# LayerNorm 2 scaled by columns after its transposition, VectorE reordered, and a seven-way threshold search

### Which function is being tuned?

```python
mod = (silu(c) @ wmod).reshape(8, 6, 1, 128)
sa, ca, ga, sb, cb, gb = (mod[:, i] for i in range(6))
ga, gb = sign(ga) * max(|ga|, 0.25), sign(gb) * max(|gb|, 0.25)
h = layernorm(x) * (1 + ca) + sa
x = x + ga * attention(h)             # softmax; averaged with a softmax without key 0
h = layernorm(x) * (1 + cb) + sb
prob = softmax(h @ Ws + bs).T         # (8 experts, 4096 tokens)
vals, routes = top_k(prob, 512)       # for each expert
y = gelu(h[routes] @ W1 + b1) @ W2 + b2
x = x + gb * scatter_add(y * vals, routes)
```

### What was edited?

LayerNorm 2 is transposed as the bare normalised values, and scale (1 + cb) and shift sb are applied per partition in the copy out of PSUM; the rows that are gathered later are still scaled by rows. In the last batch VectorE now makes both halves of those rows after both halves of the normalised values. In the body VectorE's order is new, as the diff shows. The search has three of its six counts taken by ScalarE, as sums of signs, which TensorE turns into counts by a second matmul into the same bank; it takes five rounds for the upper half of the bits and six for the lower, the last of them with three candidates, and is written out without a loop. ScalarE runs one GELU on a column behind the search.

```diff
@@ -67,7 +67,10 @@
 MX = H * T + 2
 
 
-HI_ROUNDS, LO_ROUNDS, UNROLL = 7, 8, 3
+WAYS = ((7, 7, 7, 7, 7), (7, 7, 7, 7, 7, 4))
+STEPS = [[int(np.prod(w[r + 1:])) for r in range(len(w))] for w in WAYS]
+ROUNDS = [(half, r, WAYS[half][r] > 4) for half in range(2) for r in range(len(WAYS[half]))]
+HI_ROUNDS = len(WAYS[0])
 
 
 C_ID, C_BLK, C_LOW, C_IOTA, C_HEAD, C_TILE, C_COL, C_P, C_MASK, C_N = 0, 128, 256, 384, 448, 480, 512, 520, 521, 522
...
             for t in range(TERMS):
                 if K_PART[t] == 0:
                     act.dma_start(slot_rows(k_aug[0], t), k_parts[0][:, :]).then_inc(qk_in[0], 16)
+            act.wait_ge(s["mod_t_done"], 2)
+            nc.scalar.activation(sb_t[:, :], m_bank[:, 2 * B:3 * B], ACT.Copy).then_inc(s["mod_t_read"], 1)
+            nc.scalar.activation(cb_t[:, :], m_bank[:, 3 * B:4 * B], ACT.Copy, bias=1.0).then_inc(s["mod_t_read"], 1)
             act.wait_ge(s["mod_done"], 1)
             nc.scalar.activation(mod_rows, pv_ps[0:B, 0, :].rearrange("b (c d) -> b c d", d=D), ACT.Copy
                                  ).then_inc(s["mod_read"], 1)
...
@@ -525,8 +537,25 @@
             batches(act, body)
             for i in range(2):
                 act.wait_ge(s["h2t_done"], B + i)
-                nc.scalar.activation(h2_t[:, half_cols(i)], h2t_half[i], ACT.Copy).then_inc(s["h2t_ready"], 1)
+                nc.scalar.activation(h2_t[:, half_cols(i)], h2t_half[i], ACT.Identity, bias=sb_t[:, B - 1:B],
+                                     scale=cb_t[:, B - 1:B]).then_inc(s["h2t_ready"], 1)
             router_exp(Batch(B - 1))
+
+            def count_signs(n, half, src):
+
+                act.wait_ge(s["cand_ready"], n + 1)
+                with nc.allow_low_precision(reason="even whole numbers up to 256"):
+                    for j in range(3):
+                        nc.scalar.activation(signed[j], src, ACT.Sign, bias=cand[half][:, 4 + j:5 + j], scale=-1.0,
+                                             accum_out=signs[:, j:j + 1]).then_inc(s["signs_ready"], 1)
+
+            act.wait_ge(s["hi_ready"], 1)
+            for n, (half, r, more) in enumerate(ROUNDS):
+                if half == 1 and r == 0:
+                    act.wait_ge(s["lo_ready"], 1)
+                if more:
+                    count_signs(n, half, (hi16, lo_key)[half])
+            nc.scalar.activation(warm[:, :], cst[:, 0:1], ACT.Gelu_apprx_tanh)
 
 
             def gelu(e, q):
...
@@ -727,6 +756,7 @@
 
             batches(pool, body)
             bl = Batch(B - 1)
+            gate2(bl)
             for i in range(2):
                 at = half_tiles(i)
                 pool.wait_ge(s["aggr2"], T * (B - 1) + (i + 1) * T // 2)
@@ -734,7 +764,6 @@
                 nc.gpsimd.tensor_scalar(ve2[:, at], mv2[:, at, 1], LN_EPS, None, ALU.add).then_inc(s["ve2_done"], 1)
                 pool.wait_ge(s["ve2_done"], B + i)
                 nc.gpsimd.tensor_tensor(rs2[:, at], ve2[:, at], mhalf[:, at], ALU.pow).then_inc(s["rstd2"], 1)
-            gate2(bl)
 
 
             for i in range(2):
...
@@ -874,10 +903,13 @@
                                         bv_b[:, :].rearrange("p (a h c) -> p a h c", a=1, c=DK).to_broadcast([P, T, H, DK]),
                                         ALU.add).then_inc(s["v_ready"], 1)
 
-            def bound(b):
+            def largest_sums(b):
 
                 dve.wait_ge(s["bound_done"], b.n + 1)
                 nc.vector.reduce_max(bmax[:, :], piece_bank(b)[0:64, :], AX).then_inc(s["bound_read"], 1)
+
+            def bound(b):
+
                 dve.wait_ge(s["bound_read"], b.n + 1)
                 nc.vector.tensor_copy(bk_max[:, :], bmax[32:64, :]).then_inc(s["bk_copied"], 1)
                 dve.wait_ge(s["bk_copied"], b.n + 1)
...
@@ -963,6 +995,8 @@
                     dve.wait_ge(x1_out[b.par], 16 * b.k)
                 nc.vector.tensor_tensor(x1[b.par][:, :, :], m_bank.rearrange("p (t d) -> p t d", d=D),
                                         xg[b.par][:, :, :], ALU.add).then_inc(s["x1_ready"], 1)
+
+            def statistics2(b):
                 dve.wait_ge(s["x1_ready"], b.n + 1)
                 statistics(x1[b.par], st2, mv2, b.n, "stats2", "aggr2")
 
@@ -970,11 +1004,13 @@
                 dve.wait_ge(s["rstd2"], b.n + 1)
                 if b.at_least(1):
                     dve.wait_ge(s["h2a_ready"], b.n)
+                    dve.wait_ge(s["h2t_done"], b.n)
                 normalise(xhat2, x1[b.par], mv2, rs2, "xhat2_ready")
 
             def h2_t_out(b):
                 dve.wait_ge(s["h2t_done"], b.n + 1)
-                nc.vector.tensor_copy(h2_t[:, :], m_bank).then_inc(s["h2t_ready"], 1)
+                nc.vector.tensor_scalar(h2_t[:, :], m_bank, cb_t[:, pick(b.n)], sb_t[:, pick(b.n)],
+                                        ALU.mult, ALU.add).then_inc(s["h2t_ready"], 1)
 
             def logits(b):
                 dve.wait_ge(s["lg_done"], b.n + 1)
...
@@ -1072,18 +1109,23 @@
                     residual1(pv)
                 pv_out(b, 1)
                 if hn:
+                    largest_sums(nx)
+                if hp:
+                    statistics2(pv)
+                if hn:
                     bound(nx)
                 if hp:
                     ln2_apply(pv)
+                if hn:
+                    v_out(nx)
                 combine(b, 0)
                 if hn:
-                    v_out(nx)
                     row_maxima(nx)
                 pv_out(b, 2)
+                if hp:
+                    h2_t_out(pv)
                 if b.n + 2 < B:
                     ln1(b.plus(2))
-                if hp:
-                    h2_t_out(pv)
                 if b.n + 2 < B:
                     ln1_apply(b.plus(2))
                 if hp:
...
 
-            up = cst[:, C_COL:C_COL + 4]
-
-            def first_step(half):
-
-                size = 4.0 ** ((HI_ROUNDS, LO_ROUNDS)[half] - 1)
-                for j in range(2):
-                    nc.vector.memset(step[:, j:j + 1], size * 4.0 ** (1 - j)).then_inc(s["step_ready"], 1)
-                nc.vector.tensor_scalar(cand[half][:, :], up, size, None, ALU.mult).then_inc(s["cand_ready"], 1)
-
+            up = cst[:, C_COL:C_COL + 7]
+
+            def first_candidates(half):
+
+                nc.vector.tensor_scalar(cand[half][:, :], up, float(STEPS[half][0]), 0.5, ALU.mult, ALU.subtract
+                                        ).then_inc(s["cand_ready"], 1)
 
             def of_batch(row):
 
...
@@ -1165,10 +1205,14 @@
             stats_half(1)
             aggr_half(1)
 
-            nc.vector.memset(zeros, 0.0).then_inc(s["zeros_ready"], 1)
-            first_step(0)
+            nc.vector.memset(zeros, 0.0).then_inc(s["search_set"], 1)
+            nc.vector.memset(half_n[:, 0:3], 0.0).then_inc(s["search_set"], 1)
+            nc.vector.memset(half_n[:, 3:6], float(RW // 2)).then_inc(s["search_set"], 1)
+            nc.vector.tensor_scalar(blk_h[:, :], blk[:, :], -0.5, None, ALU.mult).then_inc(s["search_set"], 1)
+            first_candidates(0)
             for i in range(2):
                 xhat2_half(i)
+            for i in range(2):
                 h2_half(i)
             logits(bl)
             router(bl)
...
-            def search_round(half, src, n, r, between=None):
+            def search_round(n, half, r, more, src):
 
                 c = cand[half]
-                dve.wait_ge(s["cand_ready"], n + (r + half + 1))
+                dve.wait_ge(s["cand_ready"], n + 1)
                 for j in range(1, 4):
                     nc.vector.tensor_scalar(junk[j], src, c[:, j:j + 1], 0.0, ALU.is_ge, ALU.add,
                                             accum_out=cnt[:, j - 1:j]).then_inc(s["cnt_ready"], 1)
-
-                nc.vector.tensor_scalar(step[:, :], step[:, :], 0.25, None, ALU.mult).then_inc(s["step_ready"], 1)
-                dve.wait_ge(s["step_ready"], n + (r + 2 * half + 3))
-                nc.vector.scalar_tensor_tensor(ahead[:, :], up, step[:, 1:2], c[:, 0:1].to_broadcast([P, 4]),
-                                               ALU.mult, ALU.add).then_inc(s["ahead_ready"], 1)
-                if between:
-                    between()
-
-                dve.wait_ge(s["tot_done"], n + (r + 1))
-                nc.vector.tensor_scalar(ge3[:, :], m_ps[:, 0, 0:3], enough, 0.0, ALU.is_ge, ALU.add,
+                if r + 1 < len(STEPS[half]):
+                    nc.vector.tensor_scalar(ahead[:, :], up, float(STEPS[half][r + 1]), c[:, 0:1], ALU.mult, ALU.add
+                                            ).then_inc(s["ahead_ready"], 1)
+                else:
+                    nc.vector.tensor_scalar(ahead[:, 0:1], c[:, 0:1], 0.5, None, ALU.add).then_inc(s["ahead_ready"], 1)
+                if n == 0:
+                    others()
+                ways = 6 if more else 3
+                dve.wait_ge(s["tot_done"], n + 1)
+                nc.vector.tensor_scalar(over_k[:, 0:ways], m_ps[:, 0, 0:ways], enough, 0.0, ALU.is_ge, ALU.add,
```

(109 more changed lines are left out.)

### What does the profiler show before the change?

The page is one execution under the profiler, slowest core; times in us unless marked ns, Lnnn a source line. Parts: engine busy times, 40 slices in busy tenths (PEclk is TensorE's granted clock), DMA queues, the critical chain, the costliest instruction groups (busy, mean ns, idle before and its releaser), DMA issues.

```text
span 450.9 us, 8439 instructions
## 1 busy us (share of the span) xinstructions
PE 339.6 (75%) x2939; PEld 122.6 (27%) x2939; DVE 274.4 (61%) x820; ACT 284.3 (63%) x332; POOL 196.0 (43%) x194
## 2 busy tenths in 40 slices
PE   2489999999999999999999993200149999098840
PEld 2222223222222222232222221000036554043330
DVE  5619487669668677876794267799875554051100
ACT  5379999999998999999999990000005444033220
POOL 6729235236145144352360022000046888888664
PEclk9979999999999999999999996555558999688895
DMA  5652423052061150340430102400012565455322
GB/s 145 142 192 80 111 64 104 26 145 70 25 196 44 57 157 28 104 110 4 132 84 11 64 1 73 141 0 1 0 36 73 151 141 99 59 94 106 49 23 23
DMA packets 40880, 35.68 MB, mean 79 GB/s; under 512 B 4444, under 2 KB 38524, under 8 KB 40708
## 3 DMA queue, kind: packets, MB, share of 16 engines
q1 hardware_dynamic: 33540, 28.01, 21.5%
q0 software_dynamic: 6144, 6.43, 8.9%
q10 hardware_dynamic: 1152, 0.66, 0.6%
HBM read 13.80 MB, written 8.54 MB: 50 GB/s over the span
## 4 chain that ended last, share of the span: by engine, by line
PE 34%; DVE 20%; POOL 17%; issue 12%; ACT 9%; DMA 5%; DVEq 1%; POOLq 1%; SPq 0%; ACTq 0%
PE acc L1485 16%; POOL out L768 9%; PE acc L1471 9%; ACT probs L514 8%; PE acc L1374 5%; POOL qk_aug L754 4%; DVE qk_aug L1187 4%; DMA out<-qk_aug,idx_out 2%; DVE xhat L804 1%; DVE nn L941 1%; PE acc L1379 1%; DVE st L809 1%; DVE pv_sb L927 1%; POOL rs L615 1%; POOL xg L623 1%
## 5 line engine op out<-in xcount | busy, mean ns | idle before, releaser
L514 ACT ACTIVATE probs<-acc 128x1024 f32<-128x1024 f32 x256 | 238.7, 1072 | 14.2 <-PE acc L1471 13.6
L1485 PE MATMUL acc<-probs,v_aug 128*32 128x512 f32 x1024 | 136.8, 607 | 5.1 <-DVE pv_sb L927 4.2
L1471 PE MATMUL acc<-qk_aug 64*128 64x512 bf16 x512 | 81.2, 387 | 8.2 <-DMA qk_aug<-k_part 7.1
L754 POOL DMA_INDIRECT qk_aug<-h_rows,idx_in x32 | 35.3, 1104 | 63.1 <-issue 60.2
L768 POOL DMA_INDIRECT out<-qk_aug,idx_out x32 | 52.8, 1649 | 14.4 <-issue 9.1
L927 DVE STREAM_TRANSPOSE pv_sb<-acc 128x512 f32<-128x512 f32 x32 | 22.6, 707 | 25.6 <-PE acc L1485 25.6
L1471 PEld LDWEIGHTS acc<-qk_aug 64*128 64x128 bf16 x512 | 17.0, 94 | 76.2 <-ACT probs L514 58.4
L1485 PEld LDWEIGHTS acc<-probs,v_aug 128*32 128x32 f32 x1024 | 20.2, 108 | 55.9 <-issue 33.3
L561 ACT ACTIVATE qk_aug<-acc 128x256 f32<-128x256 f32 x2 | 0.8, 384 | 52.7 <-PE acc L1646 52.7
L633 POOL CAST q_part<-qf 128x512 bf16<-128x512 f32 x7 | 4.3, 610 | 66.6 <-DVE qf L836 66.6
L1661 PE MATMUL acc<-probs,qk_aug 128*128 128x512 f32 x56 | 30.2, 691 | 0.0
(11 more groups left out here) (192 smaller groups left out, 520.4 us busy)
## 6 DMA issues: line engine op xcount, KB each, us to landing
qk_aug<-q_part SPq DMA_DIRECT2D x48, 128.0 KB, 2.4
qk_aug<-k_part SPq DMA_DIRECT2D x45, 128.0 KB, 2.6
h_rows<-h2e SPq DMA_DIRECT2D x8, 528.0 KB, 3.0
qk_aug<-in_w SPq DMA_DIRECT2D x16, 256.0 KB, 3.3
x_in_sb<-in_x SPq DMA_DIRECT2D x8, 256.0 KB, 2.9
mod_b<-mod_rows SPq DMA_DIRECT2D x1, 2048.0 KB, 7.3
out<-x SPq DMA_DIRECT2D x8, 256.0 KB, 2.5
qk_aug<-h_rows,idx_in POOLq DMA_INDIRECT x32, 2.9
```

The lines of the kernel that those rows point to most:

```text
L514: nc.scalar.activation(probs[u % 4][:, 2 * half:2 * half + 2, :], pairs[(2 * g + half) % PAIRS], ACT.Exp).then_inc(s["exp_done"], 1)
L754: nc.gpsimd.indirect_dma_start(rows[q][:, c, :], None, h2_dram[:, :], bass.IndirectOffsetOnAxis(ap=idx_in[q][:, c:c + 1], axis=0)).then_in ...
L1471: ins = mm(pairs[pair % PAIRS][:, side, :], side_rows(k_aug[b.par], side, hp, slice(kt * P, (kt + 1) * P)), side_rows(q_aug[b.par], side, ...
L1485: ins = mm(pv_bank[32 * j:32 * j + VC, :], v_aug[b.par][:, kt, hg * HG + j, :], probs[u % 4][:, j, :], start=kt == 0, stop=kt == T - 1, sk ...
```

### How fast was the old version?

| what | value |
|---|---|
| time, median of 3 runs | 452.82 us |
| time of the profiled execution | 452.69 us |
| its span | 450.9 us |
| a batch of attention, 133.70 to 164.80 us | 31.10 us: TensorE busy 29.96, VectorE 23.30, ScalarE 29.91, GpSimd 11.82 |
| from the last weighing to the search, 270.50 to 286.60 us | 16.10 us: VectorE busy 10.96, TensorE 5.72 |
| the threshold search, 286.60 to 319.40 us | 32.80 us: VectorE busy 30.74, ScalarE 0.00 |
| first gather | 331.44 us |
| ScalarE's table load ahead of the first GELU | 337.83 us, 1.28 us |

### What did the forecast say?

TensorE was to bound the attention batch at 29.96 us, and the search was a chain with nothing beside it. Terms of -4.3, -1.3, -5.3 and -0.3 us summed to -11.2 us: 441.6 us, range 436.5 to 447.5.

### Faster or slower?

Slower: a run takes 1.6% more time than it did.

The changed kernel takes 459.69 us (median of 4 runs, 458.72 to 460.6) against 452.51 us before (median of 4 runs): a ratio of 1.0156 with a 95% interval of 1.0133 to 1.0179. It is 7.2 us slower; 441.6 us, in a range of 436.5 to 447.5, was predicted.

The account below looks back on a forecast made before the run.

Parts of the forecast that it names:

- The step that failed: Attention batch: VectorE's new order pulls both TensorE waits forward about 1.3 us; 0.7 us in each of six, -4.3 us.
- Behind the last batch, -1.3 us for the row products: From the first normalised half to the logits: two row products of each half leave the path, -1.3 us.
- The search, -5.3 us: Search: eleven rounds, 2.4 us each, the last 1.9, replace fifteen of 2.03 us; 27.3 us against 32.8, -5.3 us.
- The GELU table's earlier load, -0.3 us: Behind the first expert's input: the 1.28 us table load comes earlier, most of it lying beside matmuls, -0.3 us.
- Everything behind shifts with the first gather: From the first gather to the end: everything follows from that gather and shifts with it, no term of its own.
- The strongest way to the other side: Search: a sign count with its sum costs 1.0 us, round 3.6, search 39, kernel about 457 us; chance of slower 0.03.

### Why was the prediction wrong?

The main cause of the 7.2 us lost is VectorE's new order in the attention batch. With the old order put back and all else of the change kept, the kernel took 446.14 us against 459.69 with it and 452.5 before; with the new order alone in the kernel before it took 464.23 us. The order costs 13.5 us where a gain of 4.3 was forecast.

**The step that failed** said that the new order pulls TensorE's two waits of 0.57 us in a batch forward by about 1.3 us, and that VectorE, "busy without a gap there, will give some of it back at the third transposition" of the weighed values: 0.44 us of the 1.14 gained. Two things were wrong in it.

First, VectorE did not stay without gaps. The old list was tight because each long piece covered a round trip to another engine. Counted from the residual sum, the new list starts the second transposition only 0.5 us earlier, not 1.3, since TensorE hasn't finished the group until then, and VectorE idles 0.84 us. The statistics then come late, GpSimd's rstd (the reciprocal standard deviation of LayerNorm 2) behind them too, and VectorE idles 0.73 us for it. The copy of v, moved ahead of the combination of the weighed values, no longer stands in front of the load of the flag on which VectorE branches and no longer covers it: 0.58 us. Together 2.15 us, and the third transposition begins 11.38 us after the sum instead of 9.38. The copy of the transposed LayerNorm 2, which was to come 1.3 us earlier, begins 11.96 us after the sum instead of 11.29. TensorE, which had to wait 0.57 us twice, waits 2.10 us once: +0.96 us in a batch, and a batch that keeps its clock takes 32.0 us instead of 31.1. In the changed kernel, putting the statistics alone back gave 448.74 us, 10.9 us less; putting the combination alone back gave 456.24 us, 3.5 less. The second can't be read as the combination's share: TensorE's wait only moved, to the transposition of LayerNorm 2, whose bank the copy of v empties (2.03 us), a batch that kept its clock still took 32.0 us, and in the profiled execution four batches lost the clock instead of five.

Second, a wait was priced at its own length, and this one was long enough to cost more. In five of six batches TensorE's granted clock fell to 0.50, the 1.2 GHz level, behind 2.07 us or more without work; four of them took 33.5 to 34.0 us, and the last, which has less work, 32.6 instead of 30.0. With eight matmuls put into that wait, whose results nobody reads, the clock stayed at 1.00, the batches took 31.6 to 32.5 us and the kernel took 451.88 us: 7.8 us less, more than half of what the order costs. From the first residual sum to the seventh six batches took 185.5 us before, 192.4 with the new order and these matmuls, and 199.4 with the new order and the falls: 6.8 us of gaps and 7.1 of clock. With the new order alone in the kernel before they took 195.1 us, with two falls at some 1.5 us each.

The Trainium skill, in "TensorE: Matmul & The Clock Gate", section "Part 1: The HAM clock gate", says that the reduced clock is the default state of the array and that activity lifts it. These traces agree with that: the granted clock was 0.50 behind the empty stretch in five of six batches, and 1.00 in all six where the stretch was filled.

**The other steps:**

- *Behind the last batch, -1.3 us for the row products.* Right: the stretch from the last weighing to the search's first count went from 16.09 to 14.71 us, -1.4.
- *The search, -5.3 us.* Right in kind, a little small: 26.12 us instead of 32.83, -6.7. ScalarE's three counts do bound a round, as forecast, but one takes 0.49 us and the readout of its sum hides beside the next, so that they start 0.5 us apart. Three counts and the last readout take 1.59 us, within the estimate of 1.5 to 1.8, and from there to the next round's start it takes 0.68 us: a round took 2.27 us, not 2.4, which over ten rounds makes 1.3 us.
- *Two slips of arithmetic* hardly matter: six batches at 0.7 us are 4.2 us and not 4.3, and 27.3 us for the search are 5.5 less than 32.8 and not 5.3. The sum would have been 441.5 us instead of 441.6.
- *The GELU table's earlier load, -0.3 us.* The load left that place, and nothing was gained: ScalarE's first GELU starts 7.70 us behind the first gather instead of 7.75, as it now waits 1.37 us for TensorE, whose granted clock is 0.50 there. The third index product starts 12.28 us behind the first gather instead of 11.75, but 11.35 in the kernel with only the combination put back, which has the early load as well. The runs differ in when the granted clock returns to 1.00: some 12 us behind the first gather in the changed kernel, 11 before, 10 in that third one.
- *Everything behind shifts with the first gather.* Nearly: that stage took 119.5 us before, 121.0 in the changed kernel, 119.8 with the old order put back, 121.2 with the statistics alone put back, 119.1 with the combination alone put back, 119.6 with the matmuls in the wait, and 120.7 with the new order alone in the kernel before. The differences don't go with the change, and their cause stays open.
- *The column scaling inside a batch*, not priced at all: 0.12 us in a batch, as its copy takes 0.78 us with the old order where a plain one took 0.66.
- *The strongest way to the other side* was sought in the price of a sign count. It lay in the order, which the prediction passed over: VectorE's backlog "only moves the waits within the batch".

What the row products, the search and the table load gave is read from the stages of the profiles. No run takes them apart; together with the column scaling they gave 6.4 us with the old order put back.

### What carries over to other kernels?

Before moving a piece in an in-order engine's list, write down for each piece which round trip it covers, and count the time from a common start to every release that another engine waits for, not only to the one that is to come earlier. Here one release came 0.5 us earlier and the next 2.0 us later. And a matmul engine's two short waits that lie far apart can't be priced like one long wait: here two of 0.57 us, 9 us apart, never lowered the clock in a batch, and one of 2.1 us mostly did. Look at the granted clock behind each wait, and if a long one can't be avoided, work that nobody reads may be cheaper than none. Here it saved 7.8 us.

### What did the runs show of the hardware that was not expected?

- Shorter waits can do it when two lie close together. With the new order alone in the kernel before, TensorE waited 0.74 to 1.18 us, worked 1.2 to 1.3 us and waited 1.27 to 1.59 us. The clock fell in two of six batches (waits of 0.74 and 1.59 us, and of 0.75 and 1.28) and stayed at 1.00 in four, three of them with 0.74 and 1.27 or 1.28 us. With only the statistics put back, waits of 0.57 and of 1.05 to 1.39 us, some 8 us apart, left it at 1.00 in all six batches. What decides between the two outcomes at the same waits stays open.
- A sum read out on ScalarE shows as an instruction of 0.19 us of its own, but it costs next to nothing between two counts: three counts of 128x256, 0.49 us each, started 0.5 us apart.
- A load of a flag with a branch on it can cost VectorE more than half a microsecond. In the changed kernel, where the last, short step of the combination stands ahead of it, VectorE idled 0.56 to 0.89 us there in seven batches; in the kernel before, with the copy of v, 0.68 us, in that place, it didn't idle in six of seven. With only the combination put back the idle time was gone in six batches again. That the load and not the branch takes the time isn't shown.
